# A graph convolution kernel in fp32: last chunk of x transposed earlier, scaled x in parts of three groups, two copies of first sums moved forward

## The edit

Five places change. The scaled x becomes ready in parts that begin at groups 0, 3 and 6, instead of 0, 2 and 5. VectorE's copy of piece 0 comes one part of a piece earlier, and so does its add of piece 17. ScalarE copies the bank of piece 1 behind the sums of piece 5 instead of piece 6. SyncE issues the load of the last chunk of x for the transpose ahead of the first load of plain rows of x. VectorE transposes that last chunk between `collect(0)` and the first output, and no longer behind the first half of `collect(3)`.

```diff
-CUTS = (0, 2, 5)
+CUTS = (0, 3, 6)
...
 LATER = (6, 3)
-SOONER = {8: (6, 1), 9: (6, 0), 12: (5, 3), 13: (5, 3), 17: (6, 2)}
+SOONER = {0: (6, 2), 8: (6, 1), 9: (6, 0), 12: (5, 3), 13: (5, 3), 17: (6, 1)}
...
-COPIED = {1: 6, 2: 7, 4: 9}
+COPIED = {1: 5, 2: 7, 4: 9}
...
             squares(0)
             squares(1)
             squares(2)
+            squares(3)
             rows(0)
-            squares(3)
             rows(1)
             rows(2)
             rows(3)
...
             dve.wait_ge(const_loaded, 5 * 16)
             dve.wait_ge(dinv_out_ready, QUARTERS)
             collect(0)
+            turn_x(3)
             for f in range(0, 3):
                 output(f)
             collect(1)
...
             collect(3, range(0, 2))
-            turn_x(3)
             for f in range(11, 13):
                 output(f)
```

## The program it belongs to

```python
# x (8192, 128), adj (8192, 8192), all float32
deg = jnp.sum(adj, axis=0) + 1.0
dinv = deg ** (-0.5)
adj_ = dinv[:, None] * adj * dinv[None, :]
support = x @ weight
out = adj_ @ support + x @ self_weight + bias
out = jax.nn.relu(out) + x
mu = jnp.mean(out, axis=-1, keepdims=True)
var = jnp.mean((out - mu) ** 2, axis=-1, keepdims=True)
return (out - mu) * jax.lax.rsqrt(var + LN_EPS) * ln_gamma + ln_beta
```

## Where the time went without the edit

| what | before |
| --- | --- |
| median of 3 runs | 971.62 us (971.47 to 973.01) |
| the profiled execution's own time | 972.38 us |
| its span in the trace | 969.8 us |
| TensorE busy | 921.2 us (95% of the span) |
| VectorE busy | 826.4 us (85%) |
| ScalarE busy | 715.7 us (74%) |
| GpSimd busy | 297.6 us (31%) |
| TensorE (L424) waits for VectorE's copy L624 | 1.1 us, once |
| TensorE (L424) waits for GpSimd's scaled x L323 | 0.9 us, twice |
| TensorE (L424) waits for VectorE's add L626 | 0.3 us, once |
| TensorE (L454) waits for VectorE's transpose L648 | 3.8 us, once |
| TensorE (L466) waits for VectorE's collect L661 | 0.9 us, once |

### Profiler output for the unedited kernel

One profiled execution on the slowest core, in us unless ns is written; L12 is line 12 of the kernel. 1 busy time (PEld: TensorE's weight loads), 2 busy tenths in 40 slices (PEclk: granted clock), 3 DMA queues, 4 the chain that ended last, 5 costly groups with the idle time before them and its releaser, 6 DMA issues.

```text
span 969.8 us, 21773 instructions
## 1 busy us (share of the span) xinstructions
PE 921.2 (95%) x8576; PEld 456.8 (47%) x8576; DVE 826.4 (85%) x726; ACT 715.7 (74%) x2572; POOL 297.6 (31%) x503
## 2 busy tenths in 40 slices
PE   0899999999999999999999999999999999999983
PEld 0344444444444444444444444444444444445673
DVE  7898999898888889888798788898887898873987
ACT  6898776687877868868777877679688687771654
POOL 1332224223233133124123232331331231221676
PEclk9999999999999999999999999999999999999997
DMA  9999999988999979988898988999898998999222
GB/s 340 381 375 316 377 318 297 340 312 306 305 320 310 328 283 332 315 300 321 301 327 299 318 306 309 317 298 339 290 329 302 306 326 291 326 238 220 75 67 76
DMA packets 255174, 286.95 MB, mean 296 GB/s; under 512 B 39952, under 2 KB 252944, under 8 KB 255072
## 3 DMA queue, kind: packets, MB, share of 16 engines
q1 hardware_dynamic: 254912, 285.24, 87.2%
q0 software_dynamic: 160, 0.33, 0.2%
HBM read 281.35 MB, written 4.19 MB: 294 GB/s over the span
## 4 chain that ended last, share of the span: by engine, by line
PE 83%; DVE 7%; SPq 3%; DMA 3%; POOL 2%; issue 1%; ACT 0%; DVEq 0%; POOLq 0%
PE bank L424 81%; SPq L239 3%; DMA store<-in_adj_dram 3%; DVE store L615 1%; DVE bank L689 1%; DVE stats L705 1%; DVE partial L632 1%; DVE store L698 1%; DVE agg L661 1%; PE bank L437 1%; POOL dinv L317 0%; DVE agg L626 0%; PE bank L466 0%; PE bank L454 0%; POOL rstd L372 0%
## 5 line engine op out<-in xcount | busy, mean ns | idle before, releaser
L424 PE MATMUL bank<-store,xs 32*128 32x512 f32 x8104 | 872.2, 588 | 2.4 <-DVE agg L624 1.1
L536 ACT ACTIVATE junk<-store 128x512 bf16<-128x512 f32 (+1 forms) x1238 | 659.1, 534 | 194.6 <-DVE store L615 106.8
L615 DVE STREAM_TRANSPOSE store<-store 128x1408 f32<-128x1408 f32 (+2 forms) x384 | 601.9, 1588 | 113.5 <-DMA store<-in_adj_dram 104.5
L424 PEld LDWEIGHTS bank<-store,xs 32*128 32x128 f32 x8104 | 414.2, 185 | 457.5 <-issue 449.0
L536 ACT ACTIVATION_READ_ACCUMULATOR junk<-store 128x1 f32 x1238 | 232.3, 188 | 0.0
L626 DVE TENSOR_TENSOR agg<-agg,bank 128x2048 f32<-128x2048 f32 x65 | 146.3, 2251 | 3.9 <-PE bank L424 3.9
L331 POOL COPY xs<-xs 32x1408 f32<-32x1408 f32 (+2 forms) x24 | 31.5, 1314 | 325.4 <-DMA xs<-in_x_dram 325.4
L323 POOL TENSOR_TENSOR xs<-xs,dinv 128x256 f32<-128x256 f32 (+3 forms) x72 | 67.2, 948 | 3.8
L317 POOL TENSOR_TENSOR dinv<-degree,minus_half 128x2 f32<-128x2 f32 (+3 forms) x48 | 59.1, 1231 | 1.9
L297 POOL TENSOR_TENSOR row_sum<-partial 128x11 f32<-128x11 f32 (+2 forms) x24 | 5.0, 208 | 174.4 <-ACT junk L536 159.8
L287 POOL TENSOR_TENSOR first_sum<-partial 128x11 f32<-128x11 f32 (+2 forms) x24 | 5.1, 211 | 107.4 <-ACT junk L536 107.4
(11 more groups left out here) (47 smaller groups left out, 185.8 us busy)
## 6 DMA issues: line engine op xcount, KB each, us to landing
store<-in_adj_dram SPq DMA_DIRECT2D x336, 704.0 KB, 7.1
store<-in_adj_dram SPq DMA_DIRECT2D x32, 576.0 KB, 9.0
store<-in_adj_dram SPq DMA_DIRECT2D x16, 448.0 KB, 7.0
store<-in_x_dram SPq DMA_DIRECT2D x16, 256.0 KB, 4.5
out_dram<-store SPq DMA_DIRECT2D x16, 256.0 KB, 2.3
xs<-in_x_dram SPq DMA_DIRECT2D x21, 176.0 KB, 2.8
xs<-in_x_dram SPq DMA_DIRECT2D x2, 144.0 KB, 9.0
xs<-in_x_dram SPq DMA_DIRECT2D x1, 112.0 KB, 6.6
```

The lines of the kernel that those rows point to most:

```text
L424: mm = nc.tensor.matmul(to[:, q, :], xs[strip, k % 2, g, :], tiles[strip, :, SQ * g:SQ * g + SQ], start=g == 0 and not continues(n), stop= ...
L536: nc.scalar.activation(junk[:, count[0] % 2, 0:size].rearrange("p (t r) -> p t r", r=SQ), chunk_store(n)[:, tiles, SQ * g:SQ * g + SQ], AC ...
L615: nc.vector.transpose(here, here).then_inc(transposed, 1)
```

## Expected

The prediction took TensorE to bound the kernel, its product line L424 being 81% of the chain. It summed -5.1 + 0.9 + 0.6 - 0.3 = -3.9 us to 967.7 us, range 965.9 to 969.8.

## Timing with the edit

Change in run time: -0.41%.

| what | before | after |
| --- | --- | --- |
| median of 7 runs | 971.62 us (971.03 to 973.93) | 968.43 us (967.09 to 968.73) |
| the profiled execution's own time | 972.38 us | 967.09 us |
| its span in the trace | 969.8 us | 964.5 us |
| TensorE busy | 921.2 us | 918.5 us |
| VectorE busy | 826.4 us | 826.9 us |

The ratio of the times is 0.9959, with a 95% interval of 0.9949 to 0.9969: the change makes the kernel 0.41% faster by that ratio. The medians differ by 3.2 us (0.33%), but the two traced executions by 5.3 us. The trace after is of the fastest of the seven executions, and the trace before is of one 0.8 us above its median. The experiments show a part of what such differences are made of.

The account below looks back on a forecast made before the run.

Parts of the forecast that it names:

- The gain at the end: At the end, TensorE's 3.76 us wait and 1.6 us of slow clock go, less GpSimd's lost catch-up: 5.1 us gained.
- ScalarE's earlier copy of piece 1: At the start, ScalarE's copy waits for TensorE until about 45.2 us; block 1's sums end 1.1 to 1.2 us later.
- VectorE's earlier copy of piece 0: At the start, copying piece 0 sooner removes TensorE's 1.11 us wait.
- What the start loses at full clock: Before block 1 TensorE stands about 2.9 us, giving back what it gained at the start: net 0.9 us lost.
- The clock behind the new wait: At block 1, TensorE's new wait may lower the clock, losing up to 1.6 us more; 0.6 us counted.
- way to no gain: Clock low for longer after block 1's wait, or transfers slip, costing 4 us more: 971.7 us; chance within 0.2% 0.10.
- The earlier add of piece 17: At piece 17, near the start, adding sooner saves 0.3 us.

## Looking back

### Why the prediction was right in direction and total, and which of its terms were not

The prediction was 967.7 us, range 965.9 to 969.8, faster. Measured were 968.43 us, ratio 0.9959 (0.9949 to 0.9969). When the full change was run once more, it took 968.54 us, ratio 0.9969 (0.9958 to 0.9980).

**The main cause.** The gain comes from one move: VectorE transposes the last chunk of x where it stood idle, behind the first collect, and no longer while TensorE waits for it near the end. With this move alone, even its load left where it was, the kernel took 966.21 us (ratio 0.9944, 0.9928 to 0.9961); with the load moved too, 965.61 us (0.9942, 0.9927 to 0.9957). The edits at the start (parts of three groups, the two earlier copies, the earlier add), alone, made it slower: 973.87 us (1.0021, 1.0011 to 1.0030). By the ratios that is a gain of about 5.6 us and a loss of about 2 us; their sum, 3.6 us, lies between the 4.0 and the 3.0 us that the two sets of runs of the full change give.

**The gain at the end: right, but sized a little low.** The prediction said that TensorE's wait of 3.8 us goes, that 1.6 us of slow clock behind it go too, and that GpSimd then keeps 0.3 us of that; 5.1 us in all. The traces show 5.65 us, from the first half product to the start of VectorE's last instruction (34.93 us before, 29.28 us after, and 29.28 us in every kernel with the move). TensorE's stretch up to the second half product shows both parts: 9.42 us before (934.24 to 943.66) and 3.77 us after (934.61 to 938.38). Of the 5.65 us, 3.76 are the wait, and 1.89 come from what ran behind it: 24 small products took 4.50 us, 3.4 of them at a granted clock of 0.5, and take 2.78 us now (935.60 to 938.38), and the last 0.17 us is what TensorE lost by stopping and starting again. The prediction took 4.8 us for these products, which was TensorE's busy time in a stretch of 5 us that held the first products of the second half too, and so came to 1.6 us. GpSimd, for which it took off 0.3 us, held nothing back for good: its pow for output 10 came only 4.5 us sooner (945.16 to 940.62 us), but the one for output 12 came 5.28 us sooner (952.99 to 947.71 us), like VectorE's last instruction. That is the 5.65 us less the 0.37 us by which the start came late.

**ScalarE's earlier copy of piece 1: right, and the real price of the change.** The prediction said that ScalarE, asked to copy piece 1 sooner, must stand until TensorE ends that piece, and that all its later sums slip, so that TensorE loses ahead of piece 4 what it had gained. The trace has ScalarE idle for 2.91 us until 45.46 us, GpSimd's folding of block 1 at 56.52 instead of 55.20 us, and TensorE waiting 3.07 us ahead of piece 4; predicted were 2.9 us. Putting only this copy back took the full change from 968.43 to 966.36 us. That is as much as the edits at the start cost together (2 us); part of it is the slow clock that can follow the long wait, told of below. VectorE's earlier copy of piece 0 adds to it: it stands ahead of piece 6's last transpose, and with piece 1's copy put back ScalarE's sums of piece 6 still began 0.7 us later than in the kernel before (44.86 and 44.14 us), where the prediction had seen only the 1.1 us wait that this copy saves.

**What the start loses at full clock: too high, 0.9 us against 0.37 us.** At piece 5 TensorE was 1.07 us late, near the 0.9 us forecast. By piece 13 it was only 0.28 us late, because the kernel before lost 0.8 us inside piece 12, of which 0.51 us is listed as a wait for the second part of the scaled x. The prediction had looked for this wait only in block 1 (0.34 us), though the list that it started from had two. A first part of two groups gives TensorE 1.7 us of products, while GpSimd needs 1.80 us for the pow of the other nine groups and then more for the scaling; a first part of three groups gives 2.6 us. With the parts of three groups as the only edit that wait was gone too, though the time was not measurably another (971.05 us, ratio 0.9996, 0.9987 to 1.0006).

**The clock behind the new wait: right that it may fall, too low in size.** The prediction counted 0.6 us of a possible 1.6. In two of the three traces that have the 3.1 us wait ahead of piece 4, the granted clock fell to 0.5 (1.2 GHz) just behind it and piece 4 took 9.5 us instead of 7.8, 1.7 us more; in the third it stayed at 1.00 (2.4 GHz), and that was the fastest execution of the full change, 967.09 us. The Trainium skill, in "TensorE: Matmul & The Clock Gate", section "Part 1: The HAM clock gate (the "warmup" mystery)", says that the gate has just these two rates, and that how many matmuls run at the lower one at the start of a kernel varies from run to run. The traces agree on the rates, and show such a difference in the middle of a kernel too: waits of 3.07, 3.06 and 3.06 us ended once at 1.00 and twice at 0.5. How often it happens is not settled: over whole executions the mean granted clock was 0.991 or 0.992 in eight of fourteen of the full change, and 0.993 or 0.994 in all twelve of three kernels without a long wait, which suggests that the clock fell in most of the fourteen. The prediction's way to no gain, a clock that stays low for longer than at the end or transfers that slip by 4 us, is in neither trace of the full change: the low clock cost 1.7 us here and 1.72 us in the small products at the end, and the transfers behind it 0.5 us at most.

**The earlier add of piece 17: wrong, 0.3 us against nothing.** The prediction took TensorE's 0.3 us wait for an add (L626) to be one for piece 17's. It stands ahead of piece 18, which shares its banks with piece 16, and piece 16's add did not move. The wait was 0.4 us after the change, and 0.8 us in another trace of it. What sets it is the load of piece 22: in the kernel after, the transpose behind which the add stands ran at 175.69 us, after 1.23 us of waiting for the load.

```profile
175.69 1.65 DVE L615 STREAM_TRANSPOSE store<-store 128x1408 f32<-128x1408 f32 x1 [1.23 <-DMA store<-in_adj_dram]
177.26 2.25 DVE L626 TENSOR_TENSOR agg<-agg,bank 128x2048 f32<-128x2048 f32 x1
...
179.56 2.86 PE L424 MATMUL bank<-store,xs 32*128 32x512 f32 x24 [0.36 <-DVE agg L626]
```

**The sum.** By the two traces: -5.65 + 0.37 = -5.28 us, which is the difference of their spans (969.8 to 964.5 us, 5.3 us). With the second trace of the full change, in which the clock fell, the spans differ by 2.9 us (969.8 to 966.9 us). By the medians it is -3.2 us: the traced execution of before was 0.8 us above its median, and that of after, in which the clock did not fall, 1.3 us below. The predicted -3.9 us lies between them because its errors partly cancel: 0.55 us too little gain at the end and 0.2 us too much loss at the start (0.9 less 0.3, against 0.37), against 1.1 us too little for the clock where it falls. That the total came out so near is in part luck.

### What to carry to other kernels

A transpose or other side job whose input has long been there belongs in the idle time of its engine, not in front of the products that read it; the wait it saves on TensorE also saves the slow products behind the wait (3.76 us of waiting cost 5.65 us here). On an engine that works in order, moving a copy sooner is free only if its input is ready: this copy made ScalarE stand 2.91 us and everything behind it slipped, and all that it could save was TensorE's wait for it, 0.89 us with the copy put back. Name the piece that a wait stands ahead of, by the banks it shares, before you credit an edit with removing it.

### What the runs showed of the hardware

- Waits of TensorE of nearly the same length ended differently for the clock: after 3.07 us it stayed at 1.00, after 3.06 us it fell to 0.5, in two traces. After the 3.8 us wait near the end it was low in all three traces that have it (the kernel before, the start alone, the parts alone). In each case the clock fell only once TensorE had begun its products again, 0.1 to 0.6 us later: at 939.25 us in the kernel before, where the wait had ended at 939.16 us.
- GpSimd's pow on a 128 x n tile took 0.72 us for 2 columns, 0.88 for 3, 1.01 for 4, 1.17 for 5, 1.32 for 6, 1.48 for 7, 1.64 for 8 and 1.80 for 9: about 0.15 us a column over 0.4 us. With the two cuts measured here, how the groups are cut moved when TensorE could start, not what GpSimd spent on them (59.1 us in all, before and after).
